# A new order at the head of an item, candidates stored rank by rank, and a constant in the first guess

## The edit

Candidates are stored as 8 ranks of 38 chunks, no longer as 38 chunks of 8 ranks; all views follow. On TensorE the last product of the item before is issued ahead of the first score piece. On ScalarE the copy of the output stands ahead of the first transposed piece. On VectorE the first guess divides by the constant 22 in place of the measured count of candidates, and `slope` starts 5 turns (10 maxima) later in the last tile.

```diff
@@ -55,6 +55,7 @@
 RUNS = [(KEYS * c // CHUNKS, KEYS * (c + 1) // CHUNKS) for c in range(CHUNKS)]
 CAND = CHUNKS * 8
 FIRST, SECOND = 2, 4
+USUAL_COUNT = 22.0
 ROUNDS = 4
 EXACT = 3e-5
 BEFORE_LAST = 3e-4
@@ -417,7 +418,7 @@
         scores = sb("scores", [P, SLOTS, TILES, KEYS])
         attn = sb("attn", [P, NT, 2 * BANK])
         o_sb = sb("o", [P, 2, QUERIES])
-        cand = sb("cand", [P, SLOTS, TILES, CHUNKS, 8])
+        cand = sb("cand", [P, SLOTS, TILES, 8, CHUNKS])
         junk, junk2 = sb("junk", [P, KEYS]), sb("junk2", [P, KEYS])
         junk_act = sb("junk_act", [P, TILES, CAND])
         junk_act0 = sb("junk_act0", [P, TILES, CHUNKS * SECOND])
@@ -430,7 +431,6 @@
         tops = sb("tops", [P, 2, 2, TILES])
         excess = sb("excess", [P, 2, ROUNDS, TILES])
         own_excess = sb("own_excess", [P, TILES])
-        count = sb("count", [P, TILES])
         count4 = sb("count4", [P, TILES])
         per_count = sb("per_count", [P, 2, TILES])
         w1, w2, w3 = (sb(n, [P, TILES]) for n in ("w1", "w2", "w3"))
@@ -561,6 +561,11 @@
                     pe.wait_ge(loaded[u], 16 * LOADS * (g + 1))
                 order = groups(do_s, do_t)
                 turn_at = ("s", 1) if do_s else ("t", 0)
+                if has(i, LAG + 1):
+
+                    last = NT - 1
+                    p = next(p for o in groups(has(i, 1), has(i, LAG + 1)) for kd, n, p in o if (kd, n) == ("t", last))
+                    multiply(i - LAG - 1, last, (ut - 1) % U, before_prev(i) + p)
                 for part, own in enumerate(order):
                     for kind, n, place in own:
                         if (kind, n) == turn_at and do_t:
@@ -585,12 +590,7 @@
                                                       q_st[0:SCORE_ROWS + TAU_ROWS, ut], start=True, stop=True)
                         mm.then_inc(piece_made, 1)
 
-                    if part == 0:
-                        if has(i, LAG + 1):
-                            last = NT - 1
-                            p = next(p for o in groups(has(i, 1), has(i, LAG + 1)) for kd, n, p in o if (kd, n) == ("t", last))
-                            multiply(i - LAG - 1, last, (ut - 1) % U, before_prev(i) + p)
-                    else:
+                    if part > 0:
                         for kd, n, p in order[part - 1]:
                             if kd == "t":
                                 multiply(i - LAG, n, ut, before(i) + p)
@@ -616,9 +616,18 @@
                     act.wait_ge(tau_tried, (ROUNDS - 1) * i + r)
                 for t in range(TILES):
                     w, into = (SECOND, junk_act0) if r == 0 else (8, junk_act)
-                    ins = nc.scalar.activation(into[:, t].rearrange("p (a b) -> p a b", a=CHUNKS), cand[:, u % SLOTS, t, :, 0:w], ACT.Relu,
+                    ins = nc.scalar.activation(into[:, t].rearrange("p (a b) -> p a b", b=CHUNKS), cand[:, u % SLOTS, t, 0:w], ACT.Relu,
                                                bias=ntau[:, u % 2, t:t + 1], accum_out=excess[:, u % 2, r, t:t + 1])
                 ins.then_inc(excess_made, 1)
+
+            def copy_out(i, u):
+
+                o_slot = (u - LAG - 1) % 2
+                act.wait_ge(products, NT * (i - LAG))
+                if not isinstance(i, int) or i > LAG + 2:
+
+                    act.wait_ge(out_stored[o_slot], 32 * (i - LAG - 1 - o_slot))
+                nc.scalar.copy(o_sb[:, o_slot], out_ps[:]).then_inc(out_copied, 1)
 
             def step(i, u):
                 do_s, do_t = has(i, 0), has(i, LAG)
@@ -634,6 +643,8 @@
                         if (kind, n) == turn_at and do_t:
                             act.wait_ge(tau_turned, i - LAG + 1)
                             nc.scalar.copy(q_st[SCORE_ROWS:SCORE_ROWS + TAU_ROWS, ut], turn_ps[SCORE_ROWS:SCORE_ROWS + TAU_ROWS]).then_inc(tau_in_q, 1)
+                        if (kind, n) == ("t", 0) and has(i, LAG + 1):
+                            copy_out(i, u)
                         if kind == "t" and (not isinstance(i, int) or i > LAG):
 
                             act.wait_ge(products, NT * (i - LAG - 1) + n + 1)
@@ -645,14 +656,8 @@
                             rows = P if T_PIECES[n][-1] < KCHUNKS - 1 else LAST_KEYS
                             w = len(T_PIECES[n]) * BANK
                             nc.scalar.activation(attn[0:rows, n, 0:w], at[0:rows, 0:w], ACT.Relu).then_inc(piece_used, 1)
-                    if g == 0 and has(i, LAG + 1):
-                        o_slot = (u - LAG - 1) % 2
-                        act.wait_ge(products, NT * (i - LAG))
-                        if not isinstance(i, int) or i > LAG + 2:
-
-                            act.wait_ge(out_stored[o_slot], 32 * (i - LAG - 1 - o_slot))
-                        nc.scalar.copy(o_sb[:, o_slot], out_ps[:]).then_inc(out_copied, 1)
-
+                    if g == 0 and not do_t and has(i, LAG + 1):
+                        copy_out(i, u)
                     if g == 0 and has(i, 2):
                         measure_excess(i - 2, (u - 2) % U, ROUNDS - 1)
                     if g > 0 and has(i, 1):
@@ -684,7 +689,7 @@
             def view(tile, values, width, n):
 
                 flat = tile[:, n * width:(n + 1) * width]
-                return flat.rearrange("p (a b) -> p a b", a=CHUNKS) if len(values.shape) == 3 else flat
+                return flat.rearrange("p (a b) -> p a b", b=CHUNKS) if len(values.shape) == 3 else flat
 
             def zeros_like(values):
                 return (zeros[:].unsqueeze(2) if len(values.shape) == 3 else zeros[:]).broadcast_to(list(values.shape))
@@ -709,24 +714,22 @@
 
                     dve.wait_ge(tau_split, i - 1)
                     dve.sem_inc(passed, 1)
-                V.tensor_reduce(tops[:, u % 2].rearrange("p r t -> p t r"), c[:, :, :, 0:8:7].rearrange("p t c r -> p t r c"), AX.X, ALU.max, negate=True)
-                yield from link(V.tensor_reduce(w1[:], c[:, :, :, 0], AX.X, ALU.add))
+                V.tensor_reduce(tops[:, u % 2].rearrange("p r t -> p t r"), c[:, :, 0:8:7], AX.X, ALU.max, negate=True)
+                yield from link(V.tensor_reduce(w1[:], c[:, :, 0], AX.X, ALU.add))
                 yield from link(V.tensor_scalar(nt, w1[:], -1.0 / CHUNKS, None, ALU.mult))
                 for t in range(TILES):
-                    measure_own(t, c[:, t, :, 0:FIRST], CHUNKS * FIRST, nt)
-                    ins = measure_count(t, c[:, t, :, 0:FIRST], CHUNKS * FIRST, nt, count[:, t:t + 1])
+                    ins = measure_own(t, c[:, t, 0:FIRST], CHUNKS * FIRST, nt)
                 yield from link(ins)
                 e = own_excess[:]
                 V.scalar_tensor_tensor(out=w2[:], in0=e, scalar=1.0, in1=e, op0=ALU.subtract, op1=ALU.mult)
                 yield from link(V.tensor_scalar(w1[:], e, 1.0, None, ALU.add))
-                yield from link(V.scalar_tensor_tensor(out=w1[:], in0=count[:], scalar=1.0, in1=w1[:], op0=ALU.max, op1=ALU.mult))
                 yield from link(V.reciprocal(w1[:], w1[:]))
-                yield from link(V.scalar_tensor_tensor(out=w3[:], in0=w2[:], scalar=-2.0, in1=w1[:], op0=ALU.mult, op1=ALU.mult))
+                yield from link(V.scalar_tensor_tensor(out=w3[:], in0=w2[:], scalar=-2.0 / USUAL_COUNT, in1=w1[:], op0=ALU.mult, op1=ALU.mult))
                 V.tensor_tensor(nt, nt, w3[:], ALU.add).then_inc(guessed, 1)
                 yield
                 dve.wait_ge(guessed, i + 1)
                 for t in range(TILES):
-                    ins = measure_count(t, c[:, t, :, 0:SECOND], CHUNKS * SECOND, nt, count4[:, t:t + 1])
+                    ins = measure_count(t, c[:, t, 0:SECOND], CHUNKS * SECOND, nt, count4[:, t:t + 1])
                 yield from link(ins)
                 yield from link(V.tensor_scalar(count4[:], count4[:], 1.0, None, ALU.max))
                 V.reciprocal(per_count[:, u % 2], count4[:]).then_inc(counted, 1)
@@ -737,7 +740,7 @@
                 yield from link(V.tensor_scalar(w1[:], fall[:], 1e-30, None, ALU.max))
                 V.reciprocal(per_fall[:], w1[:]).then_inc(inv_made, 1)
 
-            FIRST_LINKS, LAST_LINKS = 2 + 1 + 4 + 2 + 1, 2
+            FIRST_LINKS, LAST_LINKS = 2 + 1 + 3 + 2 + 1, 2
 
             def links_before(i):
                 if isinstance(i, int):
@@ -837,6 +840,8 @@
                     if t == 2 and has(i, 2):
                         yield from settle(i - 2, last, link)
                     if t == 3 and has(i, 1):
+                        for _ in range(5):
+                            yield
                         yield from slope(i - 1, prev, link)
 
                     dve.sem_inc(passed, 1)
@@ -848,7 +853,7 @@
                         dve.wait_ge(piece_used, before(i) + score_place(2 * t + 1, has(i, LAG)) + 1)
                         dve.sem_inc(passed, 1)
                         for c, (lo, hi) in enumerate(RUNS):
-                            ins = V.max(cand[:, u % SLOTS, t, c], scores[:, u % SLOTS, t, lo:hi])
```

(1 more changed line is left out.)

## What the kernel has to compute

```python
# x: (16, 512, 256), context: (16, 1601, 256), 16 heads of 16
qh, kh, vh = split_heads(layernorm(x) @ Wq + bq), split_heads(ctx @ Wk + bk), split_heads(ctx @ Wv + bv)
scores = einsum('bhqd,bhkd->bhqk', qh, kh) * 16 ** -0.5       # 512 x 1601 for each batch and head
# sparsemax: attn = max(scores - tau, 0), with tau such that each row sums to 1
attn = sparsemax(scores)
out = einsum('bhqk,bhkd->bhqd', attn, vh)
x = x + tanh(g_xattn) * (merge_heads(out) @ Wo + bo)
# routed experts: 8 experts, the best 2 of each row by softmax of layernorm(x) @ router_w
x = x + tanh(g_ffn) * moe(layernorm(x))
```

## Where the time went without the edit

| what | us |
|---|---|
| time, median of 3 (lowest to highest) | 7719.2 (7714.17 to 7721.12) |
| the profiled execution, time | 7722.33 |
| the profiled execution, span | 7720.4 |
| PE busy | 5764.2 (75%) |
| DVE busy | 6286.3 (81%) |
| ACT busy | 5867.6 (76%) |
| POOL busy | 2216.7 (29%) |

### One profiled run, no edit

How to read it: one execution, slowest core, us unless ns; L and a number is a source line. 1 busy time by engine, 2 the same in 40 slices (tenths; PEclk the granted TensorE clock), 3 DMA queues, 4 the chain that set the end, 5 groups by cost and what they waited for, 6 DMA issues and landing times. The chain is left out here.

```text
span 7720.4 us, 167239 instructions
## 1 busy us (share of the span) xinstructions
PE 5764.2 (75%) x20864; PEld 1911.7 (25%) x20864; DVE 6286.3 (81%) x51708; ACT 5867.6 (76%) x13220; POOL 2216.7 (29%) x10037
## 2 busy tenths in 40 slices
PE   8966777776776776767767777677777776899999
PEld 5531111111111111111111111111111111566666
DVE  5559999999999999999999999999999997444443
ACT  3329889998998998988989999899999997222222
POOL 2213333333333333333333333333333333000000
PEclk9986666666666666666666666666666766899999
DMA  6651111111111111111111111111111111111110
GB/s 210 219 177 23 30 29 28 30 30 28 29 32 29 29 31 27 30 26 29 31 28 30 30 29 32 27 29 29 32 28 31 29 31 37 63 46 49 40 44 22
DMA packets 315602, 344.11 MB, mean 45 GB/s; under 512 B 113912, under 2 KB 238464, under 8 KB 314240
## 3 DMA queue, kind: packets, MB, share of 16 engines
q1 hardware_dynamic: 311936, 324.40, 15.4%
q0 software_dynamic: 2304, 8.39, 0.3%
HBM read 212.38 MB, written 120.10 MB: 43 GB/s over the span
## 5 line engine op out<-in xcount | busy, mean ns | idle before, releaser
L851 DVE MAX8 a_cand<-a_scores 128x8 f32<-128x42 f32 (+1 forms) x38912 | 4367.2, 186 | 213.6 <-issue 210.5
L619 ACT ACTIVATE a_junk_act<-a_cand,a_ntau 128x304 f32<-128x304 f32 (+1 forms) x4096 | 2065.9, 517 | 102.6 <-DVE a_ntau L725 51.3
L584 PE MATMUL a_ring<-a_q,a_k 99*128 99x512 bf16 (+1 forms) x3328 | 1487.4, 560 | 743.4 <-ACT a_scores L643 438.1
L647 ACT ACTIVATE a_attn<-a_ring 128x1024 f32<-128x1024 f32 (+1 forms) x1792 | 1648.9, 969 | 128.8 <-PE a_ring L584 126.4
L643 ACT COPY a_scores<-a_ring 128x1024 f32<-128x1024 f32 (+1 forms) x2048 | 1605.5, 825 | 143.7 <-DVEq L817 74.5
L580 PE MATMUL a_ring<-a_k,a_q 96*128 96x512 bf16 (+1 forms) x4096 | 1324.3, 453 | 404.2 <-ACT a_scores L643 371.0
L534 PE MATMUL a_out<-a_attn,a_v 128*16 128x512 f32 (+1 forms) x6656 | 1545.9, 795 | 1.7 <-ACT a_attn L647 1.7
L580 PEld LDWEIGHTS a_ring<-a_k,a_q 96*128 96x128 bf16 x4096 | 361.3, 115 | 2031.5 <-ACT a_attn L647 980.0
L619 ACT ACTIVATION_READ_ACCUMULATOR a_junk_act<-a_cand,a_ntau 128x1 f32 x4096 | 823.1, 201 | 0.0
L584 PEld LDWEIGHTS a_ring<-a_q,a_k 99*128 99x128 bf16 (+1 forms) x3328 | 306.1, 123 | 1590.2 <-ACT a_scores L643 1215.6
L1187 ACT ACTIVATE e_hid<-e_hid_ps,e_b_in 128x512 f32<-128x512 f32 x256 | 172.9, 686 | 669.8 <-PE e_hid_ps L1134 669.4
(11 more groups left out here) (172 smaller groups left out, 5911.8 us busy)
## 6 DMA issues: line engine op xcount, KB each, us to landing
a_k<-k_parts SPq DMA_DIRECT2D x1536, 50.0 KB
k_parts<-p_ks SPq DMA_DIRECT2D x48, 800.5 KB, 7.4
o_parts<-a_o SPq DMA_DIRECT2D x1024, 32.0 KB, 1.6
e_o<-o_parts SPq DMA_DIRECT2D x64, 512.0 KB, 6.5
p_ctx<-in_ctx_t SPq DMA_DIRECT2D x16, 1601.0 KB, 8.5
v_heads<-p_v SPq DMA_DIRECT2D x16, 1536.0 KB
a_q<-q_parts SPq DMA_DIRECT2D x1536, 16.0 KB
a_v<-v_heads SPq DMA_DIRECT2D x256, 96.0 KB
```

Source lines behind the costliest of these rows:

```text
L584: mm = nc.tensor.matmul(at[0:rows, m * BANK:(m + 1) * BANK], k_st[0:SCORE_ROWS + TAU_ROWS, ut, c * P:c * P + rows], q_st[0:SCORE_ROWS + TA ...
L619: ins = nc.scalar.activation(into[:, t].rearrange("p (a b) -> p a b", a=CHUNKS), cand[:, u % SLOTS, t, :, 0:w], ACT.Relu, bias=ntau[:, u % ...
L647: nc.scalar.activation(attn[0:rows, n, 0:w], at[0:rows, 0:w], ACT.Relu).then_inc(piece_used, 1)
L851: ins = V.max(cand[:, u % SLOTS, t, c], scores[:, u % SLOTS, t, lo:hi])
```

## Measured

The edit saved 3.8% of the run time.

The changed kernel takes 7424.9 us (median of 4 runs, 7423.5 to 7430.83), against 7718.6 us before: a ratio of 0.9622, with a 95% interval of 0.9605 to 0.9638, so 294 us less. The time lies inside the range of the prediction (7330 to 7620) and 25 us from its likeliest case.

A forecast was written before the change was run, and what follows sets the result against it. ScalarE and VectorE were taken to bound the attention phase, with ScalarE left as the limit. Idle cuts of 0.8 us at the head and 0.3 elsewhere, 1.1 us times 256, gave 280 us less, softened to 7450 us; range 7330 to 7620.

The forecast's parts named there:

- The head of the item: ScalarE at an item's start: waits of 0.73 and 0.47 us go, 0.3 us returns, about 0.8 us less idle.
- 0.3 us less idle on ScalarE elsewhere: Attention phase, ScalarE away from the item's head: 0.3 us less idle per item.
- VectorE becomes lighter: VectorE per item: counts and link save about 1.0 us, reductions perhaps 0.3; with less waiting, 1.5 to 1.9 us less.
- That both engines must become quicker for the time to fall: Attention phase: ScalarE (21.2 us per item) and VectorE (21.8) have little slack in 23.8 us, so both must quicken.
- The later slope: VectorE: the delayed slope removes much of 0.6 us of waiting per item.
- The two risks: Maxima's strided stores: 7 ns more leaves about 7600 us; constant count: 120 unsettled tiles, not 40, about 7850 us.

## Review

### Why the prediction was right, and the steps in it that failed

The prediction was 7450 us, in a range of 7330 to 7620; measured are 7424.9. Its sum was 1.1 us per item from idle time of ScalarE, at 256 items: 0.8 us at the head of the item and 0.3 us elsewhere. Measured are 1.13 us per item. Its parts:

- **The head of the item.** It was said that ScalarE's waits for the last product (0.73 us) and for the first transposed pieces (0.47 us) would go, and that 0.3 us would come back because the first score piece now stands behind that product. Both waits, together 1.22 us per item before, are gone from the trace, and the wait of the score copies for TensorE went from 0.05 to 0.26 us. So the mechanism was right; the gain in idle time was 1.0 us, not 0.8. This is the main cause of the measured outcome: with the head alone put back into its old order, the changed kernel took 7638 us in place of 7425, so 213 of the 294 us hang on it. With TensorE's half kept and only ScalarE's output copy put back behind the transposed pieces it took 7529 us: a wait of 0.43 us per item returned, and the time per item rose by 0.41 us.
- **0.3 us less idle on ScalarE elsewhere.** The prediction named no wait for this term, and the trace does not show it as idle time. ScalarE's waits for VectorE did fall, by 0.22 us per item, but its waits for GpSimd's guesses rose by 0.18, and its work per item came out 0.08 us shorter. Too little at the head and too much elsewhere cancelled in the sum, and that is luck. In times the split looks closer: VectorE's changes without the new head brought 82 us, 0.32 us per item, and the head on top of them 213 us, 0.83 us per item. In the other order it is 151 us for the head and 144 us for VectorE's changes, so no split of the 294 us is the only right one.
- **VectorE becomes lighter.** Four counts and a link less were said to be worth 1.0 us of its time per item, the reductions 0.3 us. Putting the measured count back into the changed kernel added 0.9 us of busy time per item, and putting the layout back 0.36 us (4623.8/225 against 20.19 us). Together VectorE's busy time fell by 1.19 us per item. These sizes were about right. With the waits, VectorE was said to gain 1.5 to 1.9 us; its idle time per item did not fall at all (1.88 us before, 1.93 after). ScalarE was indeed left as the busier of the two, 95% of the stretch against 91%.
- **That both engines must become quicker for the time to fall.** This step failed. The new head alone, with VectorE's instructions as they were, took 7569 us, 151 us less than before; VectorE's changes alone took 7638 us, 82 us less. The two engines were not in lockstep: each had idle time of about 2 us per item, and some of that could be taken up from either side. VectorE's relief was paid only in part. Put back one at a time, its 0.9 us of counting cost 65 us, 0.25 us per item, the old reductions 22 us and the early slope 4 us, which is within noise; put back all together they cost 144 us, 0.56 us per item for 1.3 us of work. A wait of ScalarE was paid nearly one for one once VectorE was lighter (0.41 us for 0.43), but with VectorE as it was the new head took away 1.0 us of waits and brought only 0.59 us. What is right in the step is that the halves help each other: 294 us together, 233 us as a sum of each alone. With the head alone, ScalarE's wait for VectorE's first guess rose from 0.13 to 0.46 us per item and its wait for a settled slot from 0.33 to 0.50 us.
- **The later slope.** It was said to take away much of VectorE's 0.6 us of waiting for GpSimd. The wait did shrink, from 0.71 to 0.39 us per item, but this bought nothing: starting slope early again gave 7429 us, the same time within the intervals, although VectorE's wait grew by 42 us in 5000. The idle time merely changed its place.
- **The two risks.** The strided store of the eight-wide maxima was feared at 39 us for each nanosecond, so that 7 ns would leave about 7600 us. Their records did grow by 7 ns, from 186 to 193, but 56 of them took 5.88 us before and 58 took 6.09 us after, 0.105 us each in both; the 7 ns lie under the next instruction. A nanosecond more in the length of such a record was not a nanosecond of VectorE's time. The constant in the first guess did leave more tiles unsettled, but 45 in place of 40, not 120.

The sum came out close because its largest part was read from two short waits of ScalarE that came in nearly every item (207 and 197 times in 215), and because the errors in its two parts cancelled. The condition beside it, that VectorE's relief was needed too, did not hold, and it hid that more than half of VectorE's 1.2 us per item is not paid out.

### What to carry to other kernels

Divide the busy and idle time of each engine by the items in a window. Here two engines stood about equally close to the period of 23.3 us (VectorE with 21.4 us of work, ScalarE with 21.1), so the busy share did not tell which change would pay. What told them apart was two short waits of ScalarE at the same place of nearly every item, and closing these was worth most; shortening VectorE's wait for GpSimd brought nothing. In this kernel, relief of one of the two engines alone paid only in part, between a quarter and six tenths of what was taken away, and more once the other engine was relieved too. So undo each part alone before giving it a price. A short instruction that waits for a late product can often be moved into a gap that another instruction leaves, and the product into a gap of its own engine.

### What the runs showed of the hardware

The last product of an item cost TensorE less at its new place. Windows on it in the two timelines, before and then after (the granted clock is the third number from the end):

```profile
3517.30:3519.00 1.70, 1.70 (x3) 0.09 (x2) 1.70 (x16) 1.15 (x2) 0.09 (x1) 0.50 0.02 5
```

```profile
3501.30:3502.20 0.90, 0.89 (x2) 0.11 (x2) 0.90 (x11) 0.90 (x5) 0.55 (x4) 1.00 0.00 0
```

At its old place, behind 1.58 us of idle time and two transposed pieces, it ran at a granted clock of 0.50 of the full rate, that is 1.2 GHz, in 1.89 us. At its new place, as the first work after 2.36 us of idle time, the clock was still at 1.00, 2.4 GHz, and it took 1.03 us. Over 5000 us its two instructions averaged 1041 ns before and 763 ns after:

```profile
L534 PE MATMUL a_out<-a_attn,a_v 65*16 65x512 f32 x430 | 403.3, 1041 | 0.0
```

```profile
L534 PE MATMUL a_out<-a_attn,a_v 65*16 65x512 f32 x450 | 303.1, 763 | 502.2 <-ACT a_attn L658 502.2
```

So it meets the full clock often, not always. In the timeline of the changed kernel between 1000 and 6000 us, 117 of 221 products took less than 1.15 us and 59 more than 1.8 us; before, none and 207 of 215. What the new order costs ScalarE goes with it: a score copy of ScalarE had to wait for TensorE behind 8 of the 117 quick products (3.8 us in all), and behind 51 of the 59 slow ones (41.2 of the 58.2 us). One slow case, in a stretch with a granted clock of 0.50:

```profile
3479.32 1.89 PE L534 MATMUL a_out<-a_attn,a_v 65*16 65x512 f32 x2 [2.63 <-ACT a_attn L658]
...
3482.21 1.01 ACT L654 COPY a_scores<-a_ring 128x1024 f32<-128x1024 f32 x1 [0.82 <-PE a_ring L585]
```

No run separates how much of the gain of TensorE's new order comes from the clock and how much from the earlier issue. The Trainium skill, "TensorE: Matmul & The Clock Gate", section "Part 1: The HAM clock gate", says that the clock has only these two levels; the windows at 0.50 and 1.00 agree.

The reductions on VectorE took longer when their values lay far apart. With the values of a rank 32 bytes apart, the reductions over 304 and 152 values took 699 and 415 ns, 1.87 ns for each further value; with them side by side 471 and 301 ns, 1.12 ns. With nothing but the layout put back into the changed kernel they took 702 and 417 ns. The slope is taken between two reductions that differ in their operation too, a maximum and a sum. The Trainium skill, "SBUF — State Buffer", Specifications, says that SBUF needs two or more hits on each 16-byte line for its full bandwidth; the trace agrees for these reads. For the maxima's stores, 152 bytes apart, it shows no loss of rate: 105 ns for each maximum in either layout.
